# One copy of each sent row with a number per expert, matmuls on half arrays, and twenty weight pairs on ScalarE's DMA queue, in an attention block with a mixture of experts

## The chip, the cores and the metric

The kernel runs on one core of a Trainium2 chip. The metric is the time of one execution on the device, in microseconds (us). A core has TensorE (PE, its weight loads PEld), VectorE (DVE), ScalarE (ACT), GpSimd (POOL), SyncE (SP, which here only asks for DMAs), and 16 DMA engines. SBUF is the on-chip memory, PSUM holds the matmuls' results in eight banks; both have 128 partitions.

## What is computed

```python
x = x + layernorm(attn(layernorm(x)))   # x: (2, 512, 256)
x = x + layernorm(ffn(layernorm(x)))

def attn(x):
    ct = concat([shifted_by_one(x), x], -1)
    z = sigmoid(relu(ct @ W_act.T))             # 128 complex numbers a token
    z = z / running_max(abs(z))
    kv = running complex product of z over the 512 tokens
    r = sigmoid(relu(ct @ W_rec.T))
    return (kv @ W_val.T) * r ** 4

def ffn(x):                                     # 1024 tokens, 64 experts, 6 of them for each token
    w, idx = top_k(softmax(x @ gate_w.T), 6);  w = w / sum(w)
    routed = sum over the 6 of w * (silu(x @ w1[idx].T) @ w2[idx].T)     # 176 hidden units
    g, u = split(x @ shared_gate_up.T)
    return routed + (silu(g) * u) @ shared_down.T
```

All numbers are float32.

## The kernel before

The program writes out what each engine does in order, with semaphores between the engines. There are 1024 tokens in 8 tiles of 128, and 64 experts.

**Routing.** After the attention half, the normalised rows of a token tile stand in SBUF (in_row, L297). TensorE turns them (turn_unit, L680) and multiplies them with the gate (logits, L715). VectorE picks the six best experts of each token (choose, L1087), TensorE counts how many tokens ahead of it chose the same expert (rank, L746), and VectorE makes the six slot numbers of a token (place, L1103): expert times 1024 plus rank. This is done for three groups of tiles: four, two and two (UNIT, L253). The first group's choose and place stand inside the second batch's running product on VectorE (L1211 to L1225: level, choose(0), level, place(0), level, ...).

**Sending.** x_slots in HBM has 1024 rows for each expert. SP first fills the first 128 of every expert with empty rows (L322), then y_rows with zeros (L325), then asks for eight pairs of experts' weights (L335). A row is 256 numbers and eight more, W = 264, of which the first tells where the expert's output for it is to be stored. That place differs for the six choices of a token, so each row stands six times in SBUF: rows0 and rows1, copied by ScalarE (copy_rows, L580), with the numbers written by POOL (positions, L433). POOL sends the rows by 48 indirect DMAs, one for each of 8 tiles and 6 choices (send, L483): each waits for the one two before it in its group. In the last group each choice waits for the choice before it, and SP loads an expert's rows back (load_rows, L331) as soon as the choices that may hold it have landed (L341 to L345).

**The expert loop.** s counts blocks of 128 rows: the 64 experts and two extra blocks for experts with more than 128 tokens. For each s TensorE turns the next block (turn_rows, L870: 2 transposes), then makes the hidden units of block s (hidden, L852), then the output of s - 1 (output, L863). Two experts form a pair that shares one weight buffer: 128 weight columns for each expert (L856), then 112 that hold the remaining 48 of both (48, 16 unused, 48; L859). hidden uses all 112 columns for each expert, of which ScalarE takes its 48 rows through Silu (L651); the other rows of hT_r are zero, so that output can use all 112 rows (L867). VectorE copies the turned rows and the places (take_rows, L1265) and the output (take_output, L1274) and has one step of the token weights (weigh, L1118) in each of s = 4 to 25; POOL stores each output in y_rows by an indirect DMA (L521). SP loads rows eight blocks ahead, and after every second one a pair eight pairs ahead (L364 to L375): eight buffers are its own, eight more lie where the sent rows were. For s = 12 it first fetches the two extra blocks and their weights (load_extra, L347), once POOL has filled these blocks ahead of its scatter 4 (L508 to L518).

**The end.** SP loads y_rows back for the six choices; VectorE and TensorE sum them with the token weights, and the last normalisation is stored.

## Time and profile before

| what | us |
|---|---|
| runs: lowest, median, highest | 301.95, 304.54, 304.94 |
| the profiled execution, its own time | 304.97 |
| its span, first to last instruction | 303.2 |
| PE busy | 255.9 (84%) |
| DVE busy | 176.5 (58%) |
| POOL busy | 130.2 (43%) |
| ACT busy | 106.9 (35%) |

The page and the answers of the trace tell of one profiled execution. Its time is 1.77 us more than its span, and 0.43 above the median. Busy time is the union of an engine's instructions; idle time of an engine that nothing waits for costs nothing. A row of instructions gives its start or its count, its time, the line of the kernel and the tiles it writes and reads; what stands in brackets is the idle time before it and what ended that.

### The profile page before, as it was taken

To read this page: it belongs to the slowest core of one execution; us is meant where nothing else is said; L and a number is where in the kernel's file an instruction comes from. 1 tells how busy PE (TensorE), PEld (TensorE's weight loads), DVE (VectorE), ACT (ScalarE), POOL (GpSimd) and SP (SyncE) were. 2 spreads that over 40 slices of the span, in tenths; PEclk is the share of its full clock that TensorE was granted. 3 is DMA by queue.
4 is the path that set the end of the run, shared out by engine and by line. 5 is a ranking of instruction groups with operands and counts; after the bars stand their busy time and mean duration, and the time that the engine had idled before them with its cause. 6 is when DMAs were issued, how large, how long until landed. Compare 5 with 4: busy or idle time off the path is not lost.

```text
span 303.2 us, 4502 instructions
## 1 busy us (share of the span) xinstructions
PE 255.9 (84%) x1361; PEld 202.5 (67%) x1361; DVE 176.5 (58%) x599; ACT 106.9 (35%) x255; POOL 130.2 (43%) x166
## 2 busy tenths in 40 slices
PE   6749959493883699949899999999999999999990
PEld 6323748361352554737799999999999999963780
DVE  4439896899978558013577776444433444448184
ACT  2484651299013902251222222224444442220032
POOL 6009400004766777656574455544455544440000
PEclk9997988859697589977999999999999999999997
DMA  6999999993222222333999999996999942289613
GB/s 222 345 341 341 338 376 386 417 420 137 90 98 98 91 103 94 109 125 107 280 391 410 377 403 404 379 333 227 295 317 348 312 133 71 62 312 376 225 35 105
DMA packets 40857, 76.07 MB, mean 251 GB/s; under 512 B 4672, under 2 KB 30848, under 8 KB 40320
## 3 DMA queue, kind: packets, MB, share of 16 engines
q1 hardware_dynamic: 35264, 60.35, 57.5%
q0 software_dynamic: 5568, 15.42, 13.5%
q8 instruction: 12, 0.20, 0.3%
q14 instruction: 13, 0.11, 0.1%
HBM read 44.08 MB, written 31.67 MB: 250 GB/s over the span
## 4 chain that ended last, share of the span: by engine, by line
issue 26%; POOL 23%; DMA 22%; PE 14%; DVE 10%; ACT 3%; POOLq 0%; ACTq 0%
POOL y_rows L521 20%; DMA x_slots<-rows,slot_i 17%; PE bank L693 5%; POOL x_slots L497 3%; DMA rows<-y_rows 3%; PE bank L701 3%; DVE stats L968 3%; PE bank L906 2%; PE bank L933 1%; DMA y_rows<-zbuf,token_i 1%; PE bank L710 1%; PE bank L719 1%; DMA x_sb<-x 1%; DVE work L1321 1%; DVE mv L971 1%
## 5 line engine op out<-in xcount | busy, mean ns | idle before, releaser
L521 POOL DMA_INDIRECT y_rows<-zbuf,token_i x66 | 64.1, 971 | 61.5 <-DVE zbuf L1279 60.0
L497 POOL DMA_INDIRECT x_slots<-rows,slot_i x48 | 47.6, 992 | 58.5 <-issue 41.2
L1279 DVE COPY zbuf<-bank 128x256 f32<-128x256 f32 x66 | 28.0, 425 | 65.0 <-PE bank L867 56.7
L650 ACT ACTIVATE hT<-bank 128x128 f32<-128x128 f32 x66 | 18.3, 278 | 93.6 <-PE bank L859 93.6
L1270 DVE COPY xT<-bank 128x256 f32<-128x256 f32 x66 | 27.4, 415 | 15.4 <-PE bank L874 15.4
L741 PE MATMUL bank<-x2nT,sgu_sb 128*128 128x512 f32 (+1 forms) x48 | 26.8, 711 | 6.4 <-DVE nt L1221 6.4
L874 PE MATMUL bank<-ident,early 128*128 128x128 f32 x128 | 25.1, 278 | 6.5 <-DMA early<-x_slots 6.5
L856 PE MATMUL bank<-xT,w_sb 128*128 128x128 f32 x192 | 30.1, 281 | 0.0
L859 PE MATMUL bank<-xT,w_sb 128*112 128x128 f32 x192 | 29.7, 279 | 0.0
L866 PE MATMUL bank<-w_sb,hT 128*128 128x256 f32 x96 | 29.2, 386 | 0.0
L867 PE MATMUL bank<-w_sb,hT_r 112*128 112x256 f32 x96 | 29.0, 384 | 0.0
L874 PEld LDWEIGHTS bank<-ident,early 128*128 128x128 f32 x128 | 17.7, 142 | 14.5 <-DMA early<-x_slots 7.3
L856 PEld LDWEIGHTS bank<-xT,w_sb 128*128 128x128 f32 x192 | 26.1, 197 | 0.1
L859 PEld LDWEIGHTS bank<-xT,w_sb 128*112 128x112 f32 x192 | 25.2, 183 | 0.0
L741 PEld LDWEIGHTS bank<-x2nT,sgu_sb 128*128 128x128 f32 (+1 forms) x48 | 10.4, 226 | 19.1 <-issue 11.8
L693 PE MATMUL bank<-early,attw 128*128 128x512 f32 x32 | 15.9, 655 | 6.1 <-ACT early L607 4.5
L867 PEld LDWEIGHTS bank<-w_sb,hT_r 112*128 112x128 f32 x96 | 18.6, 194 | 2.6
L530 ACT ACTIVATE rs<-ve 128x2 f32<-128x2 f32 (+1 forms) x12 | 2.4, 202 | 50.1 <-DVE ve L977 49.9
L651 ACT ACTIVATE hT_r<-bank 48x128 f32<-48x128 f32 x66 | 17.5, 265 | 0.8
L693 PEld LDWEIGHTS bank<-early,attw 128*128 128x128 f32 x32 | 6.5, 207 | 14.4 <-issue 14.4
L866 PEld LDWEIGHTS bank<-w_sb,hT 128*128 128x128 f32 x96 | 14.7, 194 | 0.2 <-ACT hT_r L651 0.2
L701 PE MATMUL bank<-attw,early 128*128 128x256 f32 x64 | 14.1, 379 | 0.0
(204 smaller groups left out, 448.8 us busy)
## 6 DMA issues: line engine op xcount, KB each, us to landing
w_sb<-pairs SPq DMA_DIRECT2D x24, 752.0 KB, 8.0
x_slots<-hidT SPq DMA_DIRECT2D x8, 1056.0 KB, 13.3
early<-x_slots SPq DMA_DIRECT2D x64, 132.0 KB, 6.1
y_rows<-zeros SPq DMA_DIRECT2D x6, 1024.0 KB, 10.9
rows<-pairs SPq DMA_DIRECT2D x8, 752.0 KB, 8.9
rows<-y_rows SPq DMA_DIRECT2D x4, 1024.0 KB, 7.0
rows<-y_rows SPq DMA_DIRECT2D x4, 512.0 KB, 6.2
y_rows<-zbuf,token_i POOLq DMA_INDIRECT x66, 5.6
```

The source lines that it names most:

```text
L497: pool.indirect_dma_start(x_slots, bass.IndirectOffsetOnAxis(ap=slot_i[:, c, k:k + 1], axis=0), xrow[c // TB][:, c % TB, k, :], None).then ...
L521: pool.indirect_dma_start(y_rows, bass.IndirectOffsetOnAxis(ap=token_i[:, s % 16:s % 16 + 1].bitcast(U32), axis=0), yS[:, s % 8, :], None) ...
L693: mm = pe.matmul(bank[4 + 2 * b + m][:], wact_sb[:, k, m, :], xnT[:, k % KC, b, late:late + T], start=(k == 0), stop=(k == 2 * KC - 1))
L701: mm = pe.matmul(bank[c // 2][:, C * (c % 2):C * (c % 2) + C], xnT[:, k % KC, b, at:at + P], wrec_sb[:, k, :], start=(k == 0), stop=(k == ...
L741: mm = pe.matmul(bank[2 * (n % 2) + g][0:rows, :], sgu_sb[:, k, IS * g + at:IS * g + at + rows], x2nT[:, k, T * half:T * half + T], start= ...
L856: pe.matmul(h_b[u][:, 0:P], w[:, PK * k + P * u:PK * k + P * u + P], xT[:, u, k, :], start=(k == 0), stop=(k == KC - 1))
L859: mm = pe.matmul(h_b[u][0:HALF + IR, P:2 * P], w[:, PK * k + 2 * P:PK * k + PK], xT[:, u, k, :], start=(k == 0), stop=(k == KC - 1))
L866: pe.matmul(y_b[u][:, 0:C], hT[:, u, :], w[:, PW2 + C * u:PW2 + C * u + C], start=True, stop=False)
L867: pe.matmul(y_b[u][:, 0:C], hT_r[0:HALF + IR, u, :], w[0:HALF + IR, PW2 + 2 * C:PW], start=False, stop=True).then_inc(y_ps, 1)
L874: mm = pe.transpose(x_b[s % 2][:, P * k:P * k + P], src[:, P * k:P * k + P], ident[:])
L1270: dve.tensor_copy(xT[:, s % 2].rearrange("p k t -> p (k t)"), x_b[s % 2][:, 0:C]).then_inc(xT_done, 1)
L1279: dve.tensor_copy(yS[:, s % 8, :], y_b[s % 2][:, 0:C]).then_inc(y_done, 1)
```

## The change

A sent row is 256 numbers and 64, one for each expert (W = 320): the place where that expert's output for this token goes. It is made by VectorE in choose, with a running count of the token's chosen experts, so that one copy serves all six sends; copy_rows and positions are gone. The two row buffers are gone too, and all 16 weight buffers are one tile, w_all. SP asks for twelve pairs before the sends (0 to 7 and 12 to 15); the other twenty are asked for by ScalarE in the loop. The loop goes over pairs t, in groups of two from t = 2 to 25 and singly after; the remaining hidden units of each expert are made by a matmul of its own, of 64 or 48 weight columns, into partitions 0 to 63 or 64 to 111, and each expert's output from them uses its own 48 rows. The output of a pair takes four PSUM banks in turn. POOL waits for the zeros of y_rows only after the sends. Three bursts of matmuls without use of their result (keep_warm) are put ahead of turn_unit(0), turn_unit(1) and turn_unit(2).

```diff
-    W = C + 8
+    W = C + E
...
+        w_all = sb("w_all", [P, 2 * RING, PW])
...
-            for q in range(RING):
+            for q in (*range(RING), *range(RING + LATE, 2 * RING)):
                 load_pair(q)
...
-                sp.wait_ge(token_done, s + 1)
+                sp.wait_ge(token_done, s // 2 + 1)
                 load_rows(s + 8)
-                if s % 2 and s < 6 * RING:
...
-                    load_pair(q)
...
-                pool.wait_ge(copies_done, UNIT[u][-1] + 1)
                 wide = len(UNIT[u])
                 for n in range(TOPK * wide):
-                    if u == 0 and n == 20:
-                        pool.wait_ge(kv_done, 2)
-                        positions(1)
...
-                        ap=slot_i[:, c, k:k + 1], axis=0), xrow[c // TB][:, c % TB, k, :], None
+                        ap=slot_i[:, c, k:k + 1], axis=0), rows[:, c, :], None
...
-            pool.wait_ge(init_done, 16 * (E // 8 + TOPK + 1))
-            pool.wait_ge(pos_done, 2)
+            pool.wait_ge(init_done, 16 * (E // 8 + 1))
             send(0)
-            pool.wait_ge(pos_done, 4)
             send(1)
             send(2)
+            pool.wait_ge(y_init, 16 * TOPK)
...
+            def load_late(q):
+
+                act.dma_start(w_all[:, home(q), :], pairs[q]).then_inc(w_ld[home(q)], 16)
...
-            for s in range(NB):
-                u, r = s % 2, HALF * (s % 2)
...
+            for t in range(NP):
+                u, h = t % 4, h_b[t % 2]
+                act.wait_ge(h_ps, t + 1)
+                if t >= 4:
+                    act.wait_ge(y_ps, t - 3)
...
+                act.activation(hT[:, u, :], h[:, 0:2 * P], ACT.Silu).then_inc(h_done, 1)
+                act.activation(hT_r[0:HALF + IR, u, :], h[0:HALF + IR, 2 * P:3 * P], ACT.Silu).then_inc(h_done, 1)
+                if t < LATE:
+                    load_late(RING + t)
+                elif t % 3 and t - t // 3 + 2 * RING - 3 < E // 2:
+                    load_late(t - t // 3 + 2 * RING - 3)
...
+            def keep_warm(b, n):
+
+                for _ in range(n):
+                    pe.matmul(b[:], ident[:], attw[:, 0:2 * C], start=True, stop=True)
+
...
             pe.wait_ge(r_th, 2)
+            keep_warm(bank[0], 5)
             pe.wait_ge(norm_dve, 8)
             pe.wait_ge(norm_act, 8)
             turn_unit(0)
...
+            pe.wait_ge(y_mul, 4)
+            keep_warm(bank[7], 2)
...
             logits(1)
+            keep_warm(bank[7], 2)
...
+            def rest(t):
+
+                w = weights(2 * t)
                 for k in range(KC):
...
+                    for i in range(2):
+                        r, n = HALF * i, (HALF, IR)[i]
+                        at = PK * k + 2 * P + r
+                        mm = pe.matmul(h_b[t % 2][r:r + n, 2 * P:3 * P], w[:, at:at + n],
+                                       xT[:, t % 4, i, k, :], start=(k == 0), stop=(k == KC - 1))
                 mm.then_inc(h_ps, 1)
...
+            def output(*ts):
+
+                for t in ts:
+                    pe.wait_ge(h_done, 2 * t + 2)
+                    if t >= 2:
+                        pe.wait_ge(y_done, 2 * t - 2)
+                    for i in range(2):
+                        r = HALF * i
+                        pe.matmul(y_b[2 * (t % 2) + i][:, 0:C], hT_r[r:r + IR, t % 4, :],
+                                  weights(2 * t)[r:r + IR, PW2 + 2 * C:PW], start=True, stop=False)
+                for t in ts:
+                    for i in range(2):
+                        mm = pe.matmul(y_b[2 * (t % 2) + i][:, 0:C], hT[:, t % 4, P * i:P * i + P],
+                                       weights(2 * t)[:, PW2 + C * i:PW2 + C * i + C], start=False, stop=True)
+                    mm.then_inc(y_ps, 1)
...
+            pe.wait_ge(dn_cp, 4)
...
+            output(0)
+            turn_rows(2)
+            turn_rows(3)
+            output(1)
+            for a in range(*QUADS, 2):
+                turn_rows(a + 2)
+                turn_rows(a + 3)
+                main(a)
+                main(a + 1)
+                rest(a)
+                rest(a + 1)
+                if a > QUADS[0]:
+                    output(a - 2, a - 1)
...
                 dve.tensor_scalar(mask[:, at, :], left[:, at, 0:E], 2.5e38, None, ALU.is_gt).then_inc(mask_done, 1)
+                dve.wait_ge(mask_done, h + 1)
+                link(dve.tensor_tensor_scan(prob[:, at, :].rearrange("p c e -> p (c e)"),
+                                            mask[:, at, :].rearrange("p c e -> p (c e)"), zeros[:, 0:E * len(cs)],
+                                            0.0, ALU.add, ALU.add))
+                mark(dve.scalar_tensor_tensor(rows[:, at, C:W].bitcast(I32), prob[:, at, :], -float(NTOK),
+                                              turn_no[:, at].unsqueeze(2).to_broadcast([P, len(cs), E]), ALU.mult, ALU.add))
...
-            for m in range(2):
-                mark(dve.scalar_tensor_tensor(Z[:, m, 1, :], Z[:, m, 1, :], 1.0, v, ALU.add, ALU.mult))
+            mark(dve.scalar_tensor_tensor(Z[:, 0, 1, :], Z[:, 0, 1, :], 1.0, v, ALU.add, ALU.mult))
+            choose(0)
+            mark(dve.scalar_tensor_tensor(Z[:, 1, 1, :], Z[:, 1, 1, :], 1.0, v, ALU.add, ALU.mult))
             settle()
-            level(1, 2 * UP[0] - 1, T, UP[0])
-            choose(0)
-            level(1, 2 * UP[1] - 1, T, UP[1])
             place(0)
-            for dist in UP[2:]:
+            for dist in UP:
                 level(1, 2 * dist - 1, T, dist)
...
+            for a in range(*QUADS, 2):
+                take_rows(a + 2)
+                take_rows(a + 3)
+                for n in range(2 * a - 8, min(2 * a - 4, 4 + 3 * TOPK)):
+                    if n >= 0:
+                        weigh(n)
+                if a > QUADS[0]:
+                    take_output(a - 2)
+                    take_output(a - 1)
```

main(t) holds the four matmuls of both experts with 128 weight columns; RING is 8, LATE 4, QUADS (2, 26), NP 33.

## Rows read from the trace of the kernel before

**Rows 1.** The page's 40 slices of 7.58 us: granted clock, DMA share, GB/s.
```profile
PEclk9997988859697589977999999999999999999997
DMA  6999999993222222333999999996999942289613
GB/s 222 345 341 341 338 376 386 417 420 137 90 98 98 91 103 94 109 125 107 280 391 410 377 403 404 379 333 227 295 317 348 312 133 71 62 312 376 225 35 105
```
**Rows 2.** The chain that ended last, in order of time: start, us, what.
```profile
71.99 1.19 POOL x_slots L497
...
141.22 0.97 POOL x_slots L497
```
**Rows 3.** DMA issues of 72 to 98, 143 to 150, 150 to 160: KB, median us to landing.
```profile
x_slots<-rows,slot_i POOLq DMA_INDIRECT x19, 2.4
...
early<-x_slots SPq DMA_DIRECT2D x9, 132.0 KB, 2.9
...
early<-x_slots SPq DMA_DIRECT2D x6, 132.0 KB, 9.8
y_rows<-zbuf,token_i POOLq DMA_INDIRECT x5, 6.1
```
**Rows 4.** Groups of instructions: count, busy us, mean ns, idle before, releasers.
```profile
L521 POOL DMA_INDIRECT y_rows<-zbuf,token_i x66 | 64.1, 971 | 61.5 <-DVE zbuf L1279 60.0 <-issue 1.5
...
L1279 DVE COPY zbuf<-bank 128x256 f32<-128x256 f32 x66 | 28.0, 425 | 65.0 <-PE bank L867 56.7 <-DVE r L1132 3.1 <-DVE wk L1136 2.8
...
L1010 DVE TENSOR_TENSOR_SCAN rows<-rows 128x512 f32<-128x512 f32 x2 | 2.5, 1225 | 0.0
```
**Rows 5.** Stretches: length, busy (records) of PE, PEld, DVE, ACT, POOL, clock, DMA, GB/s.
```profile
148.10:268.70 120.60, 120.60 (x856) 111.00 (x855) 61.42 (x202) 38.85 (x147) 61.89 (x65) 1.00 0.84 301
268.70:303.20 34.50, 26.41 (x92) 16.98 (x90) 20.54 (x67) 5.75 (x13) 1.95 (x2) 0.95 0.54 195
```
**Rows 6.** Timeline of PE, one expert in the steady loop: start, us, line.
```profile
219.10 0.61 PE L856 MATMUL bank<-xT,w_sb 128*128 128x128 f32 x4
219.55 0.60 PE L859 MATMUL bank<-xT,w_sb 128*112 128x128 f32 x4
219.99 0.60 PE L866 MATMUL bank<-w_sb,hT 128*128 128x256 f32 x2
220.42 0.60 PE L867 MATMUL bank<-w_sb,hT_r 112*128 112x256 f32 x2
220.86 0.38 PE L874 MATMUL bank<-ident,early 128*128 128x128 f32 x2
221.08 0.39 PE L856 MATMUL bank<-xT,w_sb 128*128 128x128 f32 x2
```
**Rows 7.** Timeline of 59 to 71, around choose(0) and place(0).
```profile
59.17 1.94 PE L685 MATMUL bank<-ident,rows 128*128 128x128 f32 x8 [4.49 <-ACT rows L537]
...
61.85 3.65 PE L719 MATMUL bank<-gate_sb,x2nT 128*128 128x64 f32 x16 [0.73 <-DVE x2nT L1081]
63.02 0.69 DVE L1017 TENSOR_TENSOR rows<-zbuf 128x512 f32<-128x512 f32 x1
...
64.69 0.42 DVE L1020 TENSOR_TENSOR zbuf<-rows 128x256 f32<-128x256 f32 x1
...
70.79 0.18 DVE L1115 TENSOR_SCALAR slot_i<-topk 128x24 uint32<-128x24 f32 x1
```
**Rows 8.** Groups of instructions: the ten matmuls of L911 (512 columns) and their loads.
```profile
L911 PE MATMUL bank<-x2nT,ident 128*128 128x512 f32 x20 | 8.7, 592 | 0.0
...
L911 PEld LDWEIGHTS bank<-x2nT,ident 128*128 128x128 f32 x20 | 3.8, 190 | 4.4 <-issue 4.3
```
**Rows 9.** The page's DMA issues: the scatters, median us to landing.
```profile
y_rows<-zbuf,token_i POOLq DMA_INDIRECT x66, 5.6
```
**Rows 10.** Timeline of SP's queue around the extra blocks.
```profile
160.75 1.93 SPq L352 DMA_DIRECT2D r<-x_slots  x2
...
168.34 0.90 SPq L333 DMA_DIRECT2D early<-x_slots  x2
```

More of the change, by code:

```diff
@@ L848, in weights @@
             def weights(s):
-                return wx if is_extra(s) else w_at[home(expert(s) // 2)]
-            def hidden(s):
-                u, w = s % 2, weights(s)
-                for k in range(KC):
-                    pe.matmul(h_b[u][:, 0:P], w[:, PK * k + P * u:PK * k + P * u + P], xT[:, u, k, :],
-                              start=(k == 0), stop=(k == KC - 1))
-                for k in range(KC):
-                    mm = pe.matmul(h_b[u][0:HALF + IR, P:2 * P], w[:, PK * k + 2 * P:PK * k + PK], xT[:, u, k, :],
-                                   start=(k == 0), stop=(k == KC - 1))
-                mm.then_inc(h_ps, 1)
@@ L863, in output @@
[L863 to L874 removed]
+                return wx if is_extra(s) else w_all[:, home(expert(s) // 2), :]
@@ new lines, in main @@
+            def main(t):
+                w = weights(2 * t)
+                if is_extra(2 * t):
+                    pe.wait_ge(w_ext[0], 64)
+                    pe.wait_ge(w_ext[1], 64)
+                else:
+                    pe.wait_ge(w_ld[home(expert(2 * t) // 2)], loaded(expert(2 * t) // 2))
+                pe.wait_ge(xT_done, t + 1)
+                if t >= 2:
+                    pe.wait_ge(h_done, 2 * t - 2)
+                for i in range(2):
+                    for k in range(KC):
+                        pe.matmul(h_b[t % 2][:, P * i:P * i + P], w[:, PK * k + P * i:PK * k + P * i + P],
+                                  xT[:, t % 4, i, k, :], start=(k == 0), stop=(k == KC - 1))
@@ L1290, in _ @@
+            for t in range(QUADS[1], NP):
+                if t > QUADS[1] and t + 1 < NP:
+                    take_rows(t + 1)
+                if t == QUADS[1]:
+                    take_output(t - 2)
+                take_output(t - 1)
+            take_output(NP - 1)
             with dve.If(dve.value_load(ext_i[0:1, 2 * EXTRA:2 * EXTRA + 1], min_val=0, max_val=1)):
```

265 lines of the change are left out of this document (126 added, 139 removed).

## The prediction

> **What bounds the kernel now.** I read the page's slices first, then the chain that ended last, then each stage's timeline. The slices [rows 1] show three stages: to the ninth slice (68 us) the DMA engines are full, from there to the nineteenth (some 144 us) they are nearly idle, then TensorE is busy in nearly every slice to the end. The chain [rows 2] says what ends last in the middle stage: POOL's 48 sends, the first at 71.99 us and the last at 141.22 us, 69.23 / 47 = 1.47 us a send. Each waits for the send two before it to land, 2.4 us at the median while nothing else moves [rows 3], so the stage is latency, not bandwidth. In the last stage the chain runs over POOL's 66 scatters, yet POOL is not the bound: of its 61.5 us of waiting 60.0 are for VectorE's copy, and of that copy's 65.0 us 56.7 are for TensorE's output matmul [rows 4]. TensorE is busy for all of the 120.60 us from 148.10 to 268.70 at full granted clock (1.00, the 2.4 GHz level), with 856 records [rows 5]. One expert is 14 records: 120.60 x 14 / 856 = 1.97 us, 3.94 a pair. By the starts in [rows 6] the two transposes take 0.22, the four records of L856 0.45, the four of L859 0.44, the two of L866 0.43, the two of L867 0.44. So a record is 0.111 us with 128 moving columns and 0.216 with 256, whether it uses 128 or 112 weight columns or rows, and nothing is idle between them.
>
> **Part 1, until the sends begin.** The eight transposes of L685 took 1.94 us and the sixteen records of L719 3.65 us [rows 7], mostly in the ninth slice, where the granted clock is 5 tenths, the 1.2 GHz level [rows 1]. The five matmuls of the first keep_warm are ten records of 8.7 / 20 = 0.44 us [rows 8], 4.4 us, and TensorE was idle for 4.49 us there [rows 7], so they fit. At full clock the eight transposes take 0.9 and the logits half, 1.8: choose(0) could begin 2.8 us sooner. VectorE then adds a scan of 256 numbers (1.23 us for 512 [rows 4], so some 0.7) and a 256-wide pass (0.42 as L1020 [rows 7]) between mask and place, and one Z pass moves in there; it sheds the first level, 63.02 to 65.11 [rows 7], which comes after place now. By that order the slots are ready at some 68.5 and not 70.97 (L1115's end): -2.5, with ends -2.8 and +1.1 (the clock stays low and the two new passes cost in full). The levels end some 2 us later, and with them the second group's slots; but these are wanted only when the 24 sends of the first group are out, past 104 us, so that is covered.
>
> **Part 2, the sends.** (a) SP now asks for 12 pairs ahead of the sends, 4 x 752 KB = 3.1 MB more, and the empty rows grow by 56 x 4 B x 128 x 64 = 1.8 MB. At the 386 to 420 GB/s of the slices before 68 us [rows 1] 4.9 MB are 12 us: the engines stay full until some 81 us, while sends start at 69.5. No row shows a send beside a full queue. The lower end is the 2.4 us landing without load, no cost; the upper is the 6.1 us of scatters beside pairs [rows 3]. I take the median of all scatters, 5.6 [rows 9], which lies nearest to that. Two sends in flight take 2 x 1.47 = 2.94 us for a landing of 2.4, so 0.5 lies between; with 5.6 a send takes 3.05 us, and 11.5 us hold 3.8 sends, not 7.8: 4.0 x 1.47 = +5.9. (b) positions(1) goes from the middle of the first group: two POOL operations and their gaps, -0.9. (c) A send is 28 KB wider, 0.07 us at 400 GB/s, half of that with two in flight: 48 x 0.035 = +1.7 at most; as not all wait for a landing, +1.1. ScalarE's eight row copies go too; they lay beside the sends: nothing. Parts 1 and 2 sum to -2.5 + 5.9 - 0.9 + 1.1 = +3.6 (ends -3.7 and +8.5). The last send goes out at 144.8 and lands at 147.2.
>
> **Part 3, into the loop.** The first group of two pairs wants the rows of t = 4 and 5 turned before main(2), so the loads of slots 5 to 11 come after the last send has landed: seven at some 0.48 us of SP each (two L333 in 0.90 [rows 10]) and a landing of 2.9 [rows 3] end at 153.5; with the transposes main(2) starts at 153.9. Before, the steady loop ran from 148.1.
>
> **Part 4, the loop.** Per pair TensorE keeps 4 transposes, 4 main and 2 wide output matmuls. The rest of the hidden units was 4 matmuls of 112 weight columns; it is 4 of 64 or 48 columns now, which write partitions 0 to 63 or 64 on. The output rest was 2 matmuls over 112 rows; it is 2 over 48 rows at partitions 0 and 64. Counts and moving columns are the same, so without overlap the price is the same, 3.94 us a pair. No row shows two matmuls side by side: the bounds are none and full. I take what lies between: the two halves of the array work side by side, but records start in program order, as in [rows 6], and a matmul's second record waits for its first. Then only the second record of one half runs with the first of the other. The rest of a group of two pairs is 16 records in 9 steps, saving 7 x 0.111 = 0.78; its output rest 8 records in 5 steps, 3 x 0.216 = 0.65. A group falls from 7.89 to 6.46 us, a single pair at the end (8 in 5, 4 in 3) from 3.94 to 3.39. A change of shape inside an expert (128 to 112 weight columns and back) leaves no gap in [rows 6], so I add nothing for one. Twelve groups and seven singles: 12 x 6.46 + 7 x 3.39 = 101.3 us, to 255.2.
>
> The Trainium skill, TensorEngine Tiling (Array Packing), section Tiling Modes, speaks against this: changing the tiling mode drains the engine. No change of mode stands in this trace, so it neither agrees nor disagrees; the third rival is the mechanism with a price from rows.
>
> VectorE's work per group stays just below TensorE's: four copies of 0.425 (L1279 [rows 4]), two of 512 columns at 0.69 (as L1017 [rows 7]), two short ones, and up to four weigh passes of 0.7 in the first groups make 6.2 of 6.46. POOL has four scatters of 0.97 [rows 4] and gaps of 0.3, 5.1. ScalarE has half as many activations and so hides the twenty pair issues, at about 0.5 us each as SP's. If VectorE were late, its copies would set the six groups with weigh passes, at up to 1 us each.
>
> One stall I count: SP fetches the extra blocks ahead of slot 20's load, from 160.75 to 168.34, 7.6 us [rows 10], and only after POOL's fill, which follows scatter 3. Here scatter 3 waits for output(1), at some 153; two scatters, the clearing and two fills are some 6 us, the landing 5.6, so SP begins near 165, slots 20 to 23 are asked for near 172.5 and land at 177. The group that turns them would start at 153.9 + 3 x 6.46 = 173.3: +3.5 (ends 0 and +6).
>
> **Part 5, the end.** The last output matmul ended at 268.9 and the span at 303.2 (34.5 us in [rows 5]). Both outputs of the last pair come at once now, so POOL's last scatter follows 0.5 us later. 255.2 + 3.5 + 34.3 + 0.5 = 293.5 of span. The profiled execution took 304.97 for a span of 303.2, so 295.3; it lies 0.4 above the median of the runs shown, 304.54. I forecast **295**, 3% faster.
>
> **Rivals.** *Full overlap:* both records of a half are hidden by the other; a pair is 3.94 - 0.44 - 0.43 = 3.07, so 0.32 less for each of the 12 groups and 7 singles, 6.1, and 1 us more of the stall: 290. For it: matmuls pay by moving columns alone [rows 6]; against: a matmul's own two records. Chance 0.15. *No overlap:* the small matmuls run one after another, 31 x 3.94 = 122.3 us from 153.9 and no stall, since groups start later than their rows land: 276.2 + 34.8 + 1.8 = 313. The loss is the late start of part 3; it decides from 3.69 us a pair on, where (303.2 - 34.8 - 153.9) / 31 is reached. For it: nothing in the trace overlaps. Chance 0.17, slower. *The drain* (the page's rule above is this): at each of three changes between whole and half array in a group or single the next weights load only when the array is empty, one exposed load of 0.19 [rows 8]: 19 x 0.57 = +10.8, less 1 of the stall: 305, no change. Chance 0.17. *DMA:* twenty pairs in a second queue press on the row loads, which have two groups of lead; landings of 9.8 us, as seen beside pairs [rows 3], would cost 2 us in each of eight groups: 311, slower. Against: the loop needs 0.51 + 0.33 + 0.26 = 1.1 MB a pair, 340 GB/s, and the engines gave 377 to 410 in slices 21 to 25 [rows 1]. Chance 0.07. The forecast itself holds 0.44 (own range 291 to 300).
>
> **How the numbers follow.** A measurement of this kernel can tell about 1%, 3 us. Faster by over 1%: forecast 0.44, full overlap 0.15, and 0.03 of the drain: 0.62. Within 1%: the rest of the drain, 0.14, and 0.01 of no overlap beside a quicker start: 0.15. Slower: no overlap 0.16 and DMA 0.07: 0.23. The range from 287 to 312 takes in full overlap, the drain and the DMA case and leaves out the worst of no overlap.
>
> **What would show it.** Right: a first send near 69.5, slow sends until some 81 us, the last near 145; groups of 6.5 us in which the small matmuls partly overlap; one wait of TensorE for rows near 174; the last output near 259. Wrong: groups of 7.9 us (no overlap), TensorE idle at each change between whole and half array, VectorE or DMA as what TensorE waits for in the loop, or a first send after 72.

## The result, and the profile after

The changed kernel takes 315.8 us (median of ten runs, 313.9 to 319.0), the kernel before 303.5 in the same comparison: a ratio of 1.041 (95% interval 1.037 to 1.045), 4% slower. The forecast was 295, and the range ended at 312. Medians here and below are of all runs, ratios and intervals leave out the runs in a kernel's slower state, so the two can differ by up to 1%. The profiled execution has a span of 315.3 us, 12.1 more than before. Four marks share that out, each read from a row below or in the groups ahead of the prediction:

| stretch | before | forecast | after |
|---|---|---|---|
| start to last send | 141.2 | 144.8 | 146.0 |
| last send to steady loop (main(2)) | 6.9 | 9.1 | 13.9 |
| steady loop to last output | 120.8 | 104.8 | 114.4 |
| last output to end | 34.3 | 34.8 | 41.1 |

So the loop did get shorter, by 6.4 us where 16.0 were forecast, and the other three stretches longer by 4.7, 7.0 and 6.8 us, 18.5 in all, where the forecast had 3.6, 2.2 and 0.5.

The slices of the changed kernel (columns as in [rows 1], a slice is 7.88 us) show the new trouble. Full bandwidth now lasts to the eleventh slice, so into the sends, and the granted clock has two holes in what was an even last stage, slices 19 to 21 and 24, and a third in the tail, slice 37.
```profile
PEclk9996999995895699855789959999999999996998
GB/s 229 361 395 392 360 348 344 323 415 410 343 104 114 115 126 85 125 179 231 277 226 406 326 254 181 356 305 304 386 301 324 351 169 73 140 296 361 139 33 100
```
The burst ahead of turn_unit(0) did what part 1 counted on (the timeline of 55 to 67; compare L685 and L719 in [rows 7]): transposes in 1.06 us, not 1.94, logits in 1.97, not 3.65.
```profile
57.64 1.06 PE L669 MATMUL bank<-ident,rows 128*128 128x128 f32 x8 [0.20 <-ACT rows L524]
59.44 1.97 PE L703 MATMUL bank<-gate_sb,x2nT 128*128 128x64 f32 x16 [0.73 <-DVE x2nT L1115]
...
66.69 0.18 DVE L1155 TENSOR_SCALAR slot_i<-topk 128x24 uint32<-128x24 f32 x1
```
But the sends begin at 67.80 beside a full queue. In the chain that ended last (columns as in [rows 2]) the landings take 5.6 to 6.8 us until 86.8 us, time for six sends, and mostly some 2.5 after that:
```profile
67.80 6.80 DMA x_slots<-rows,slot_i
74.87 5.79 DMA x_slots<-rows,slot_i
80.92 5.60 DMA x_slots<-rows,slot_i
86.79 2.49 DMA x_slots<-rows,slot_i
```
One group of two pairs in the steady loop (the timeline of PE; compare [rows 6]) goes from transpose to transpose in 200.23 - 193.57 = 6.66 us, as forecast nearly (6.46). By the starts L868 takes 1.02 for sixteen records, L880 1.06 for eight, L884 1.83 for eight.
```profile
193.57 1.04 PE L901 MATMUL bank<-ident,early 128*128 128x128 f32 x8
194.44 1.95 PE L858 MATMUL bank<-work,w_all 128*128 128x128 f32 x16
196.32 1.09 PE L868 MATMUL bank<-work,w_all 128*64 128x128 f32 x16
197.34 1.13 PE L880 MATMUL bank<-w_all,sda_sb 48*128 48x256 f32 x8
198.40 1.99 PE L884 MATMUL bank<-w_all,sgu_sb 128*128 128x256 f32 x8
200.23 1.04 PE L901 MATMUL bank<-ident,early 128*128 128x128 f32 x8
```
The group before that is the loss. TensorE waits 6.74 us for rows and then works at the 1.2 GHz level, so that this group takes 193.57 - 183.89 = 9.68 (granted clock 5 tenths in slice 24). In SP's queue the reason is plain: the extra blocks are asked for at 171.70, their weights to 179.20, and only then, at 179.65, the rows of block 20.
```profile
183.89 2.13 PE L901 MATMUL bank<-ident,early 128*128 128x128 f32 x8 [6.74 <-DMA early<-x_slots]
```
```profile
171.70 1.90 SPq L356 DMA_DIRECT2D r<-x_slots  x2
...
179.20 0.41 SPq L365 DMA_DIRECT2D attw<-w2b  x1
179.65 23.87 SPq L337 DMA_DIRECT2D early<-x_slots  x19
```
By stretch (columns as in [rows 5]) the loop's clock is 0.96 and the tail's 0.89, 1.00 and 0.95 before.
```profile
159.82:274.24 114.42, 107.02 (x855) 89.23 (x854) 57.64 (x142) 24.11 (x87) 61.59 (x65) 0.96 0.80 273
274.24:315.30 41.06, 28.00 (x91) 17.49 (x89) 20.86 (x68) 4.97 (x12) 3.05 (x4) 0.89 0.53 190
```
At the end the chain goes over block 62's scatter, which takes 7.92 us to land, then a load of y_rows, then a burst of matmuls at half clock:
```profile
273.44 7.92 DMA y_rows<-zbuf,token_i
281.38 7.29 DMA w_all<-y_rows
288.81 6.31 PE bank L967 x10
295.11 5.19 PE bank L939 x24
```

### The profile page after: what moved, and what is told of

Read it like the earlier page. It is cut to its first block, busy times and chain, and to the rows that moved or that the text cites. A ratio compares the mean times of both kernels' runs of the same rounds, so it can differ in the third digit from the quotient of the medians.

```text
span 315.3 us, 4198 instructions
## 1 busy us (share of the span) xinstructions
PE 253.4 (80%) x1379; PEld 181.8 (58%) x1379; DVE 174.9 (55%) x542; ACT 81.0 (26%) x181; POOL 129.9 (41%) x163
## 4 chain that ended last, share of the span: by engine, by line
PE 40%; DMA 30%; DVE 11%; issue 10%; POOL 4%; ACT 3%; SPq 2%; ACTq 0%; POOLq 0%; DVEq 0%
DMA x_slots<-rows,slot_i 20%; PE bank L884 7%; PE bank L858 7%; PE bank L677 5%; PE bank L880 4%; PE bank L868 4%; PE bank L901 4%; PE bank L685 3%; DVE stats L1002 3%; DMA y_rows<-zbuf,token_i 3%; DMA w_all<-y_rows 2%; DMA x_slots<-r,ext_r 2%; PE bank L967 2%; DMA early<-x_slots 2%; POOL x_slots L486 2%
## 5 line engine op out<-in xcount | busy, mean ns | idle before, releaser
L629 ACT ACTIVATE sgu_sb<-bank 128x256 f32<-128x256 f32 x33 | 12.7, 383 | 114.0 <-PE bank L868 114.0
L1310 DVE COPY work<-bank 128x512 f32<-128x512 f32 x33 | 22.4, 684 | 33.3 <-PE bank L901 33.1
L858 PE MATMUL bank<-work,w_all 128*128 128x128 f32 x256 | 35.5, 294 | 1.8 <-DVE work L1310 1.8
L725 PE MATMUL bank<-x2nT,sgu_sb 128*128 128x512 f32 (+1 forms) x48 | 26.8, 710 | 11.3 <-DVE nt L1260 10.6
L858 PEld LDWEIGHTS bank<-work,w_all 128*128 128x128 f32 x256 | 33.6, 209 | 2.6 <-issue 2.5
L884 PE MATMUL bank<-w_all,sgu_sb 128*128 128x256 f32 x128 | 34.7, 411 | 0.0
L884 PEld LDWEIGHTS bank<-w_all,sgu_sb 128*128 128x128 f32 x128 | 23.7, 198 | 9.8 <-issue 7.3
L725 PEld LDWEIGHTS bank<-x2nT,sgu_sb 128*128 128x128 f32 (+1 forms) x48 | 10.2, 222 | 24.2 <-issue 11.8
L880 PE MATMUL bank<-w_all,sda_sb 48*128 48x256 f32 x128 | 20.2, 425 | 0.0
L868 PE MATMUL bank<-work,w_all 128*64 128x128 f32 (+1 forms) x256 | 19.5, 292 | 0.0
L868 PEld LDWEIGHTS bank<-work,w_all 128*64 128x64 f32 (+1 forms) x256 | 14.3, 136 | 2.7 <-issue 0.7
L685 PE MATMUL bank<-attw,early 128*128 128x256 f32 x64 | 14.1, 379 | 0.0
L880 PEld LDWEIGHTS bank<-w_all,sda_sb 48*128 48x128 f32 x128 | 11.0, 191 | 4.3 <-issue 3.7
## 6 DMA issues: line engine op xcount, KB each, us to landing
x_slots<-hidT SPq DMA_DIRECT2D x8, 1280.0 KB, 13.1
```

The source lines that it names most:

```text
L685: mm = pe.matmul(bank[c // 2][:, C * (c % 2):C * (c % 2) + C], xnT[:, k % KC, b, at:at + P], wrec_sb[:, k, :], start=(k == 0), stop=(k == ...
L725: mm = pe.matmul(bank[2 * (n % 2) + g][0:rows, :], sgu_sb[:, k, IS * g + at:IS * g + at + rows], x2nT[:, k, T * half:T * half + T], start= ...
L858: pe.matmul(h_b[t % 2][:, P * i:P * i + P], w[:, PK * k + P * i:PK * k + P * i + P], xT[:, t % 4, i, k, :], start=(k == 0), stop=(k == KC ...
L868: mm = pe.matmul(h_b[t % 2][r:r + n, 2 * P:3 * P], w[:, at:at + n], xT[:, t % 4, i, k, :], start=(k == 0), stop=(k == KC - 1))
L880: pe.matmul(y_b[2 * (t % 2) + i][:, 0:C], hT_r[r:r + IR, t % 4, :], weights(2 * t)[r:r + IR, PW2 + 2 * C:PW], start=True, stop=False)
L884: mm = pe.matmul(y_b[2 * (t % 2) + i][:, 0:C], hT[:, t % 4, P * i:P * i + P], weights(2 * t)[:, PW2 + C * i:PW2 + C * i + C], start=False, ...
```

## The experiments

### Where the 4% came from

**Extra blocks later.**
```diff
-                if s == 12:
+                if s == 24:
                     load_extra()
```


> SP asks for the two extra blocks and their weights for s = 24 and not for s = 12, so twelve blocks later; nothing else moves. Theory (SP stands in load_extra from 170.9 to 179.6 us and so asks for the rows of block 20 only at 179.65, for which TensorE waits 6.74 us and then runs one group at half clock, 9.84 instead of 6.67): the wait before the group of 183.9 is under 1 us, the granted clock of 175 to 200 us is 1.00, and the time falls by 8 to 10 us against the changed kernel's 315.8, to 306 to 308; still 1% slower than the kernel before. Rival (the rows are late because twenty weight pairs on a second queue press on every row load): a wait of the same size comes up in another group, and the time stays within 2 us of 315.8.

310.2 us, ratio 1.025 (1.017 to 1.033). The wait of 6.74 is gone, and another has come up twelve blocks on, where SP again asks for rows only behind the extra weights:
```profile
199.36 2.21 PE L901 MATMUL bank<-ident,early 128*128 128x128 f32 x8 [4.02 <-DMA early<-x_slots]
```
The time missed the forecast of 306 to 308 by that wait and the slow group behind it: the mechanism holds, and moving the request twelve blocks only moves the wait.

**Extra blocks last.** The same edit with `s == 48`.

> SP asks for the two extra blocks and their weights for s = 48. By then the rows still to be asked for (56 to 63) are turned only after the extra blocks, so what SP is late with is not wanted yet. Theory (the stall is made by SP standing in load_extra, once for each place where the rows asked for behind it are wanted within two groups; for s = 24 it came up again as 4.02 us and a group of 8.8 us at half clock): no wait of TensorE for rows over 1 us after 160 us, granted clock 1.00 from 165 to 270, and the time is 302 to 306. Rival (twenty pairs on a second queue make row loads late whatever SP does: a landing of 9.4 us beside them was seen): waits of 2 us or more come up in other groups and the time stays at 309 to 312.

306.7 us, ratio 1.006 (1.001 to 1.011): 9.1 us below the changed kernel by the medians, some 10.5 by the ratios (1.041 to 1.006). No wait for rows in the loop after 160 us is over 0.4, and in the stretch of 160 to 260 TensorE is busy for 99.66 of 100 us at clock 1.00:
```profile
160.00:260.00 100.00, 99.66 (x824) 84.03 (x823) 56.73 (x138) 22.29 (x84) 58.82 (x62) 1.00 0.86 308
```
So three quarters or more of the 12 us are this one place in SP's order. What is left can be read from this trace, whose span happens to be the 303.2 us of before. Its loop, from main(2) at 160.14 to the last output at 264.71, takes 104.6 us, 16.2 less than before. The same 16.2 are given back: 3.8 at the sends (last one 145.02), 8.2 between them and main(2), 4.2 in the tail (38.5).

**Eight pairs ahead of the sends.**
```diff
-            for q in (*range(RING), *range(RING + LATE, 2 * RING)):
+            for q in range(RING):
                 load_pair(q)
...
+                if LATE <= t < 2 * LATE:
+                    load_late(RING + t)
```


> SP asks for eight pairs ahead of the sends as in the kernel before, and ScalarE asks for pairs 12 to 15 in the loop, for t = 4 to 7. Theory (the first six sends take 5.6 to 6.8 us a pair of landings because 3.1 MB more of weights are in flight): the DMA engines come free some 7 us sooner, fewer sends are slow, the last send goes out at 142 to 143 us instead of 145.96 and the total falls by 3 to 5 us, to 311 to 313. Rival (the empty rows, which are 1.8 MB more, and the start of the sends at 67.8 us alone make them slow): the last send moves by under 1 us and the total stays within 1 us of 315.8. A further price could come from pairs 12 to 15, which are now wanted in the loop.

The first part held: of the DMA issues from 68 to 88 us eleven are sends, not seven, and they land in 2.5 us, not 5.8 (the first line is the changed kernel's, the second this one's), and the last send goes out at 141.46, though the first came at 69.61, 1.8 later than in the changed kernel.
```profile
x_slots<-rows,slot_i POOLq DMA_INDIRECT x7, 5.8
```
```profile
x_slots<-rows,slot_i POOLq DMA_INDIRECT x11, 2.5
```
The total went the wrong way: 318.6 us, ratio 1.055 (1.047 to 1.063). The wait behind the extra blocks has grown by 7.7 us: TensorE comes to it 5.2 us sooner (171.98, 177.15 in the changed kernel), and the rows, asked for at 178.51, come 2.5 us later, now that four more pairs are asked for in the loop:
```profile
186.41 1.99 PE L903 MATMUL bank<-ident,early 128*128 128x128 f32 x8 [14.43 <-DMA early<-x_slots]
```
Four and a half microseconds gained ahead of a wait for DMA were lost again in it, and more.

**No bursts.** The three keep_warm calls ahead of turn_unit(0) to turn_unit(2) are left out.

> The three keep_warm bursts are left out. Theory (part 1 of the prediction: the first burst brings the clock back to full ahead of turn_unit(0), so that its transposes take 1.06 and the logits 1.97 us): these take 1.9 and 3.6 us again, the first send goes out at 70 to 71 us and not at 67.8, and as the first sends meet a full queue anyway, only 0 to 2 us of that reach the end: 315.8 to 318. Rival (the early start is worth its full size): 318.5 or more.

317.0 us, ratio 1.045 (1.039 to 1.051). The transposes take 1.94 and the logits 3.65 us again, the first send goes out at 72.04, 4.2 us later, and the last at 147.62, 1.7 later. Against the changed kernel's 1.041 the total is no difference that can be told: the early start is real, and the full queue takes most of it.

### What the half arrays do

**One half after the other.**
```diff
-                for k in range(KC):
-                    for i in range(2):
+                for i in range(2):
+                    for k in range(KC):
                         r, n = HALF * i, (HALF, IR)[i]
```


> The four matmuls of a pair's remaining hidden units go in the order upper half k = 0, 1, then lower half k = 0, 1, and not alternating. Theory (two records run side by side only where they are of different halves and neighbours in program order, and a matmul is two records): the 16 records of a group of two pairs need 13 steps of 0.111 us and not 9, so L868 takes some 1.45 us instead of 1.02, a group 7.1 instead of 6.67 us, and the total is 3 to 6 us above 315.8. Rival (no overlap: a matmul on half an array is simply cheaper, by its 64 or 48 weight columns): L868 stays at 1.02 us and a group at 6.67.

L868 takes 1.06 us (237.51 to 238.57), a group 6.71, and the one run 314.0. The staircase asked for 1.45 and is refuted: the order hardly matters. The rival, that a matmul on half an array is cheaper by itself, is left standing by this run; the next one settles it.
```profile
237.51 1.13 PE L868 MATMUL bank<-work,w_all 128*64 128x128 f32 x16
238.57 1.14 PE L880 MATMUL bank<-w_all,sda_sb 48*128 48x256 f32 x8
```

**Both experts on one half.**
```diff
-                        mm = pe.matmul(h_b[t % 2][r:r + n, 2 * P:3 * P], w[:, at:at + n],
+                        mm = pe.matmul(h_b[t % 2][0:n, 2 * P:3 * P], w[:, at:at + n],
...
-                        r = HALF * i
+                        r = 0
```
(and the order of the kernel above)

> In every pair the remaining hidden units of both experts are written to partitions 0 to 47 or 63 (the lower half of the columns for both, one expert after the other), and the output of both from them uses weight and hidden rows 0 to 47 (the upper half of the rows for both). So the remaining hidden units of the first expert and the rows of the second expert's are lost; the count and size of the instructions stay. Theory (matmuls of different halves run side by side): with one half only nothing overlaps, the 16 records of L868 take 16 x 0.111 = 1.8 us and not 1.02, the 8 of L880 take 8 x 0.216 = 1.7 and not 1.06, a group 8.1 us and not 6.67, and the total is some 18 us above 315.8, less what the one stall for rows gives back: 328 to 334. Rival (a matmul on half an array is cheaper by itself): L868 and L880 keep their times, and a group 6.7 us.

338.5 us in one run, above the 328 to 334 of the theory. L868 takes 1.90 us, L880 1.92, a group 230.49 - 222.09 = 8.40:
```profile
222.09 1.04 PE L901 MATMUL bank<-ident,early 128*128 128x128 f32 x8
222.96 1.95 PE L858 MATMUL bank<-work,w_all 128*128 128x128 f32 x16
224.84 1.96 PE L868 MATMUL bank<-work,w_all 128*64 128x128 f32 x16
226.74 1.99 PE L880 MATMUL bank<-w_all,sda_sb 48*128 48x256 f32 x8
228.66 1.99 PE L884 MATMUL bank<-w_all,sgu_sb 128*128 128x256 f32 x8
```
A matmul on half an array is not cheaper; two halves run side by side. And 8.40 is 0.51 more than the 7.89 of two pairs before, with the same moving columns: if that is the price of the three changes of shape, each costs 0.17. The next run tests it.

**Two more changes of shape.**
```diff
                 main(a)
-                main(a + 1)
                 rest(a)
+                main(a + 1)
                 rest(a + 1)
```


> In a group the order is main(a), rest(a), main(a + 1), rest(a + 1), and not both main and then both rest: two more changes between whole and half array in each of the twelve groups. Theory A (both records of a half are hidden by the other half's, 8 + 8 records in 8 steps and the output rest 8 in 4 steps, which gives 6.14 us a group, and each of the three changes costs (6.67 - 6.14) / 3 = 0.18): a group takes 6.67 + 2 x 0.18 = 7.0 us, the total is some 4 us more. Theory B (the staircase of the prediction, without a price for a change): the two runs of 8 records take 5 steps each, 10 and not 9, +0.11: 6.8 us a group. Theory C (cheaper by themselves, no price for a change): 6.67.

A group takes 229.05 - 222.05 = 7.00 us, as theory A has it; one run gave 318.6.
```profile
222.05 1.04 PE L901 MATMUL bank<-ident,early 128*128 128x128 f32 x8
222.92 1.06 PE L858 MATMUL bank<-work,w_all 128*128 128x128 f32 x8
223.91 0.65 PE L868 MATMUL bank<-work,w_all 128*64 128x128 f32 x8
224.49 1.16 PE L858 MATMUL bank<-work,w_all 128*128 128x128 f32 x8
...
229.05 1.04 PE L901 MATMUL bank<-ident,early 128*128 128x128 f32 x8
```
So a group of 6.67 is 6.14 of full overlap and three changes of 0.18.

### What still holds the loop and the tail

All from here have the extra blocks at `s == 48`.

**Bursts at the loop's start.**
```diff
+            keep_warm(bank[0], 8)
             turn_rows(0)
...
+            keep_warm(bank[1], 2)
             turn_rows(1)
...
+            keep_warm(bank[0], 3)
             turn_rows(2)
```


> The kernel with the extra blocks at s = 48, and bursts of eight, two and three matmuls without use of their result ahead of turn_rows(0), turn_rows(1) and turn_rows(2). Theory (the loop starts late because TensorE idles for rows and then runs its first two pairs at the 1.2 GHz level: main(2) begins 13.9 us after the last send, before 6.9): the granted clock is 0.9 or more from 140 to 155 us, main(2) begins 10 to 11.5 us after the last send and the time is 2 to 4 us below the kernel without the bursts. Rival (the rows of the last choices set the start, not the clock): main(2) moves by under 1 us and the time with it.

307.0 us, ratio 1.007 (1.002 to 1.011): no gain. main(2) began 11.1 us after the last send (15.1 without the bursts), but the last send came 1.4 later, two waits for rows, 1.09 and 0.38 us, came up at 169 and 176, and the tail was 40.4. The theory's first step held in the place of main(2), though the granted clock from 140 to 155 us was 0.82 and not 0.9; its price did not.

**A longer burst after the last output.** `range(KEEP)` becomes `range(14)`.

> The extra blocks at s = 48 as before, and the burst of matmuls after the last output has 14 matmuls, not 10. Theory (the burst after it stands on the path that sets the end and runs at half clock, 5.9 to 6.3 us for ten records and not 4.5, because TensorE is idle for 3.7 to 5.8 us ahead of it): no idle time ahead of L967, its ten records take 4.4 to 4.6 us, L939 begins 1 to 1.8 us sooner after the last output, and the time falls by 1 to 1.8 us against 306.7. Rival (the landing of the last rows of y_rows sets the end): L939 waits instead and the time stays.

A miss: 308.1, median of four runs from 303.5 to 311.6. TensorE still idled for 2.01 us, and the ten records took 6.23, as slow as before.

**Eight pairs, without the stall.** The edits of eight pairs and of extra blocks last together.

> The extra blocks at s = 48, and SP asks for eight pairs ahead of the sends; ScalarE asks for pairs 12 to 15 for t = 4 to 7. Theory (the four more pairs ahead of the sends cost 4.5 us of sends, and what took that back with eight pairs was the wait of 14.4 us behind the extra blocks): the last send goes out at 141 to 142 us and not at 145, waits for rows stay under 2 us, and the time falls by 2 to 4.5 us against 306.7, to 302 to 305. Rival (TensorE's faster groups want 2.7 MB in 6.67 us, 400 GB/s, so that what is not fetched ahead of the sends is late in the loop): waits for rows or weights of 3 us and more in the loop, and the time is 306 or more.

309.9 us, ratio 1.019 (1.013 to 1.025): the rival's time, though no single wait is of its 3 us. The last send is at 141.27, but between 160 and 190 us three waits for rows of 1.5 to 2.1 us follow, 5.5 in sum, as row loads of 160 to 175 us land in 16.2:
```profile
w_all<-pairs ACTq DMA_DIRECT2D x7, 752.0 KB, 9.1
early<-x_slots SPq DMA_DIRECT2D x8, 160.0 KB, 16.2
```

**Joined.** The bursts at the start, output(1) ahead of turn_rows(2), 14 matmuls in the burst after the last output and 3 in the next.

> The extra blocks at s = 48; bursts of 8, 2 and 3 matmuls at the loop's start; output(1) ahead of turn_rows(2); 14 matmuls in the burst after the last output and 3 in the one after it. Theory (the start at half clock costs 3 us, the tail's burst 1.5 to 3): main(2) begins 9 to 11 us after the last send, L939 begins some 2 us sooner after the last output than with the extra blocks alone, and the time is 301 to 304. Rival (DMA has no room for an earlier loop, as the first bursts alone showed with no gain): waits for rows in the loop take back what the start gains, 305 to 307.

305.6 us, ratio 1.003 (0.999 to 1.008). main(2) is 10.4 us after the last send and the tail 35.9; the second burst, of six records now, takes 2.81 us. But two waits for rows of 1.50 and 1.66 us at 170.5 and 172.6 came up, and the group with them took 11.8 us, in part at the lower clock. Row loads of 160 to 175 us land in 10.6:
```profile
w_all<-pairs ACTq DMA_DIRECT2D x4, 752.0 KB, 8.9
early<-x_slots SPq DMA_DIRECT2D x11, 160.0 KB, 10.6
```

**Joined, with eight pairs.**

> All of the former, with eight pairs ahead of the sends and pairs 12 to 15 asked for by ScalarE for t = 4 to 7. Theory (start of the sends, start of the loop and tail add up): last send at 141 to 142 us, main(2) at 151 to 153, 297 to 301. Rival (DMA bandwidth in the loop): the loop's waits grow by what the sends gain, 302 to 306.

305.7 us, ratio 1.007 (1.003 to 1.011): the last send is 6.2 us sooner (141.52, 147.69 in the joined kernel), but main(2) only 2.9 (155.16, 13.6 us after the last send and not 10.4), outside the 151 to 153 of the theory. The loop gives back 1.9 more: row loads of 160 to 175 us land in 15.0, and waits for rows sum to 4.2.

**Late pairs spread.** In the joined kernel:
```diff
-                elif t % 3 and t - t // 3 + 2 * RING - 3 < E // 2:
-                    load_late(t - t // 3 + 2 * RING - 3)
+                elif 6 <= t < 27 and (t - 6) % 4 < 3:
+                    load_late(2 * RING + t - 6 - (t - 5) // 4)
```


> The joined kernel (12 pairs ahead of the sends), with the sixteen last pairs asked for by ScalarE at three of every four t from t = 6 to 26, not at two of every three from t = 4 on. Theory (a cluster of four to seven pairs asked for between 160 and 175 us fills the engines just when eight blocks of rows are asked for): row loads of 160 to 175 us land in 7 us or less and not 10.6, no wait for rows over 1 us from 160 us on, and the time falls by 2 to 5 us against 305.6, to 300 to 303. Rival (bandwidth as such, 2.5 MB or more a group): the same waits come up some groups later and the time stays at 304 to 307.

303.7 us, ratio 0.996 (0.990 to 1.003). The row loads did what the theory said: those of 160 to 175 us land in 6.0, from 163 on no group waits, and main(2) to last output takes 104.7 us (109.5 in the joined kernel). The time lies between theory and rival, and its interval overlaps the joined kernel's:
```profile
w_all<-pairs ACTq DMA_DIRECT2D x4, 752.0 KB, 5.4
early<-x_slots SPq DMA_DIRECT2D x11, 160.0 KB, 6.0
```

**Spread, with eight pairs.** One pair at each of t = 0 to 7, the last sixteen from t = 8.

> The same with eight pairs ahead of the sends, one pair at each of t = 0 to 7 and the last sixteen at four of every five t from 8 to 27. Theory (clusters): the earlier last send, 141 to 142 us, reaches the end, 298 to 302. Rival (bandwidth as such): the loop must now fetch 24 pairs, and the waits for rows return, 304 to 308.

302.7 us, ratio 0.989 (0.976 to 1.002), four runs from 297.6 to 304.6, too wide to tell. The profiled execution took 304.2: its last send is at 144.42 and not at 141 to 142, row loads of 160 to 175 us still land in 11.4 and one wait of 1.75 us is left.

**One queue.** The pairs of the spread kernel asked for by SP behind its row loads.

> The spread kernel with its twenty late pairs asked for by SP in the queue of the row loads and not by ScalarE in one of its own, at nearly the same t. Theory (what counts is the bytes in flight and not the queue): within 3 us of the spread kernel. Rival 1 (a second queue takes bandwidth from the row loads): rows land sooner, 3 us or more faster. Rival 2 (one queue makes rows stand behind pairs): rows land later, 3 us or more slower.

305.0 us, ratio 1.005 (1.000 to 1.009): above the spread kernel by 1.4 us in the medians and some 2.6 by the ratios, within the 3 us of the theory, but near its end. One wait of 4.12 us ends at 165, for rows that SP asked for between pairs, at 157.04, 160.46 and 162.00. So the second queue does no harm by itself that a single queue would have spared.

**Eight pairs, two t later.** As spread with eight pairs, with `2 <= t < 2 * LATE + 2` and the last sixteen from t = 10.

> As the spread kernel with eight pairs ahead of the sends, but pairs 8 to 15 are asked for at t = 2 to 9 and the last sixteen at five of every six t from 10 to 28. Theory (what makes rows late is pairs asked for in the loop's first groups, when the engines also refill all row buffers): row loads of 160 to 175 us land in 8 us or less and not 11.4, waits for rows between 160 and 190 us sum to under 1 us, last output some 2 to 4 us sooner, 298 to 301. Rival (bandwidth as such): waits come up some groups later, as pairs now come closer together there, and the time is 302 to 305.

301.9 us, ratio 0.996 (0.992 to 1.001). Row loads of 160 to 175 us land in 6.6 (11.4 in the kernel before this one); waits sum to 2.5 us (0.46, 0.21, 1.82), not under 1, and the clock is 1.00 from 140 to 255. Main(2) starts at 155.56, the last output ends at 262.66, the tail is 36.0. It is 4% faster than the changed kernel, and not to be told from the kernel before the change, nor from the spread kernel with its twelve pairs ahead of the sends (0.996 too).

**The last loads held back.** In that kernel, SP waits for block 62's scatter ahead of the loop with L380.

> The later_eight kernel, with SP waiting for block 62's scatter before it asks for any of the last loads of y_rows. Theory (two loads of 1 MB asked for ahead of it make this scatter late): it lands in 5 us or less and not 8.2. But the loads held back are then asked for together, 3 MB at some 400 GB/s, so that the end moves by -1 to +2 us. Rival (the landing of 8 us comes from the four scatters in a burst): it stays at 7 us or more, and the end comes 4 us later.

302.3 us, ratio 0.995 (0.990 to 1.001). The scatter lands in 2.40 us, so the loads asked for ahead of it had made it late; but the load behind it now takes 11.31, and L971 begins at 275.37, 275.77 before (14.1 and 13.1 us after the last output). The long landing stood on the chain without setting the end.
```profile
260.51 2.40 DMA y_rows<-zbuf,token_i
263.92 11.31 DMA w_all<-y_rows
275.37 2.81 PE bank L971 x6
```

## Why the prediction was wrong

The forecast had a span of 293.5 us, and the profiled execution took 315.3. Of the 21.8 us the stall behind the extra blocks is 6.9, the end 6.3, the start of the loop 4.8, the loop's groups and single pairs 2.7 and the sends 1.1.

**The step that failed** is "One stall I count", +3.5 us with ends of 0 and +6. The place was right: rows of block 20, behind the extra blocks. Its times were not. Scatter 3 went out at 160.85 and not at some 153, so SP began the extra blocks at 171.70 where the forecast had 165. Their requests, weights included, took 8.0 us (7.6 forecast from [rows 10]), and the rows came 4.2 us later, at 183.8 and not at 177: 6.8 late. TensorE was late as well, but only by 3.9 us, wanting them at 177.15 and not at 173.3: main(2) began 5.9 us late, but three groups from there took 17.3 us and not 19.4, since the first of them has no output of an earlier pair. So the wait was 6.74 us and not 3.5 (with 0.66 a group ahead), and the step had no term for what follows a wait: the group after it ran at the 1.2 GHz level, 9.68 us, 3.0 more. Together 10.4. That this place costs that much is shown by moving the request: 9.1 us came back by the medians, 10.5 by the ratios. Without the stall the forecast would still have been missed, by the end and the start of the loop.

**Part 1** was right in mechanism, and luck added to its size: the first send came at 67.80, 4.2 us sooner than before, where 2.5 were forecast. Transposes and logits gave 2.6 of the 2.8 us that they were to give. But the transposes also began 1.5 us sooner than before (57.64, 59.17), and in later kernels, whose TensorE work is alike up to there, they begin anywhere from 57.41 to 60.62.

**Part 2** was right in mechanism and short in size: sends beside a full queue land in 5.6 to 6.8 us (5.6 taken), but the queue stayed full until some 87 us, not 81. From first to last send it took 78.2 us, where 75.3 were forecast. The earlier first send hides most of that, so that the last send, 145.96 for 144.8, is nearly right by luck. With eight pairs the sends land in 2.5 and the last one is 4.5 us earlier.

**Part 3** was 4.8 us too short, from last send to main(2). The rows came as forecast: TensorE's last wait for them ends 8.5 us after the last send (8.7 forecast). But between that and main(2) the forecast had 0.4 us of transposes, and the rows show 5.35:
```profile
154.47 1.31 PE L901 MATMUL bank<-ident,early 128*128 128x128 f32 x6 [1.57 <-DMA early<-x_slots]
155.71 1.13 PE L880 MATMUL bank<-w_all,sda_sb 48*128 48x256 f32 x4
...
158.64 1.35 PE L901 MATMUL bank<-ident,early 128*128 128x128 f32 x8
159.82 1.95 PE L858 MATMUL bank<-work,w_all 128*128 128x128 f32 x16
```
The transposes of more blocks and output(1) stand there. At the full clock of the loop the same records take 3.1 us, so some 2.7 us are work that the forecast left out and 2.2 are the 1.2 GHz level (granted clock 5, 7 and 8 tenths in slices 19 to 21), after waits for rows. With bursts the stretch is 10.4 to 13.6 us.

**Part 4**: the group's time was nearly right, 6.67 for 6.46, and by the wrong mechanism, so the small miss is luck: the staircase has 0.32 us too little overlap and nothing for the changes, which cost 0.53, and the two errors partly cancel. The staircase is refuted by the order of halves, cheap matmuls by the same half. Two rivals are true at once: full overlap (0.89 + 0.86 us off a group, where the staircase had 0.78 + 0.65), and the drain, 0.17 to 0.18 at each change on average, where the rival had 0.19 from [rows 8]. The Trainium skill's TensorEngine Tiling (Array Packing), section Tiling Modes, says both: different tiles work in parallel, and a change of mode empties the engine. This case's runs agree with both sentences, with 8.40 against 6.67 us for the first and 7.00 against 6.67 for the second. Of single pairs the same sum gives 3.07 + 0.53 = 3.60, which is what one takes (262.17 to 265.77).

**Part 5** was 6.3 us too short. Singles hand over both outputs of a pair together, so SP could ask for the first load of y_rows only 1.5 us ahead of the last output's end, 5.2 before:
```profile
272.78 10.55 SPq L380 DMA_DIRECT2D w_all<-y_rows  x4
```
```profile
263.69 7.44 SPq L383 DMA_DIRECT2D rows<-y_rows  x4
```
If all loads simply ran that much later, this would be 3.7 us. That is argued, not shown, and the last experiment speaks against its full size: there the first load went out 1.8 us behind the last output's end, 3.2 later than in the kernel without the added wait, and that cost 1.0 us until L971. The burst of L967 at half clock, 6.31 us where its counterpart took 4.53, is 1.8 more. With fewer matmuls in that burst and more ahead of it the tail was 34.9 to 37.0. That half clock alone costs the 1.8 is only argued: the longer burst alone did not bring the clock back. How the 6.3 us divide stays open.

**The rivals.** Full overlap and the drain are both shown, as parts of a group. No overlap is refuted. The DMA rival, at 0.07, was too small: it priced pairs pressing on row loads at 2 us in each of eight groups, and with its lead "two groups" safe. The kernel as changed hides it behind the extra blocks. With that wait gone, in all seven versions that kept the early requests the row loads asked for between 160 and 175 us landed in 8.6 to 16.2 us, and five of them had waits for rows after 160 us, of 1.5 to 5.5 us in sum, never the rival's 16. What decides is when the pairs are asked for: these seven ask for four to six from 160 to 170 us. The two versions that ask for two there, each with nothing else changed against one of the seven, have landings of 6.0 and not 10.6, and of 6.6 and not 11.4.

What stays open: why the transposes of turn_unit(0), and with them the first send (67.6 to 70.8 us with the bursts ahead of turn_unit), come up to 3 us apart in kernels whose TensorE work is alike up to there, which moves the last send as well; and how the 8.2 us from last send to main(2), in the kernel with the extra blocks last, divide between clock and rows.

## What to carry to other kernels

When a loop gets faster, go through every one-off request that stands in a queue ahead of the loop's own loads, and ask how many groups of lead are left behind it; put it where what it delays is not wanted for as long as it takes, weights and landings included. Price a wait of TensorE with the slower clock of the work after it. A gain ahead of a wait for DMA can be lost in that wait: the 4.5 us of the sends reached the end in no kernel here that can be told, even with the pairs asked for later. And 16 us of shorter loop, with the extra blocks out of the way, just made up for what the change had cost at the sends, the loop's start and the end; none of the later versions can be told from the kernel before.

## What the runs showed of the hardware

Matmuls of different array halves run side by side, also where four records of one half stand ahead of four of the other in program order: 1.06 us for sixteen, 1.02 where the halves alternate, 1.90 where all use one half. The three changes of a group, from the whole array to halves of the columns, to halves of the rows and back, cost 0.51 to 0.53 us together, and two more between whole array and halves of the columns 0.33. An indirect DMA of a row tile lands in 2.5 us with little else moving and in 5.6 to 6.8 beside a full queue. After 6.74 us without work a group of TensorE took 9.68 us and not 6.67.
